# The rotation sum of a grouped attention: computed on POOL instead of VectorE

### What is the reference?

```python
def _rope(x, pos):
    ...
    x1, x2 = jnp.split(x, 2, axis=-1)
    return jnp.concatenate([x1 * cos - x2 * sin, x1 * sin + x2 * cos], axis=-1)
```

### What was edited?

The sum of the cosine and the sine part leaves VectorE's program. POOL does it in its own program, the sum of piece m - 1 after the sine product of piece m, the last one at the end.

```diff
+        def roped_sum(pool, n, m):
+            pool.wait_ge(s_sin, PIECES * n + m + 1)
+            pool.wait_ge(s_cos, PIECES * n + m + 1)
+            pool.tensor_tensor(piece(roped, m), piece(roped, m), piece(swap, m), ALU.add).then_inc(s_rope, 1)
+
         def sines(n):
             for m in range(PIECES):
                 pool.wait_ge(s_sw[m], 32 * n + 32)
                 pool.tensor_tensor(piece(swap, m), piece(swap, m), table(sin, m), ALU.mult).then_inc(s_sin, 1)
+                if m:
+                    roped_sum(pool, n, m - 1)
+            roped_sum(pool, n, PIECES - 1)
...
-        def roped_sum(n, m):
-            dve.wait_ge(s_sin, PIECES * n + m + 1)
-            dve.wait_ge(s_cos, PIECES * n + m + 1)
-            dve.tensor_tensor(piece(roped, m), piece(roped, m), piece(swap, m), ALU.add).then_inc(s_rope, 1)
-
...
         def begin(first):
             for m in range(3):
-                roped_sum(0, m)
-            for m in range(3):
                 low(0, m)
             ahead.vector_stats(dve, B - 1)
             maxima(0, (0,))
-            for m in (3, 4):
-                roped_sum(0, m)
             for m in (3, 4):
                 low(0, m)
             maxima(0, (1, 2))
...
             for m in range(PIECES):
                 cosine(dve, m, nxt.n)
                 pT_low(cur.n, TURNS[m])
-                if m == 3:
-                    roped_sum(nxt.n, 0)
-            roped_sum(nxt.n, 1)
             outputs_low(cur.n, (0,))
-            roped_sum(nxt.n, 2)
             low(nxt.n, 0)
             low(nxt.n, 1)
             outputs_low(cur.n, (1,))
-            roped_sum(nxt.n, 3)
             low(nxt.n, 2)
             outputs_low(cur.n, (2,))
-            roped_sum(nxt.n, 4)
             outputs_low(cur.n, (3,))
             maxima(nxt.n, (0,))
             low(nxt.n, 3)
```

### What did one profiled run look like?

How to read it: one execution, slowest core, us unless ns; L and a number is a source line. 1 busy time by engine, 2 the same in 40 slices (tenths; PEclk the granted TensorE clock), 3 DMA queues, 4 the chain that set the end, 5 groups by cost and what they waited for, 6 DMA issues and landing times. The chain is left out here.

```text
span 1308.5 us, 23029 instructions
## 1 busy us (share of the span) xinstructions
PE 1184.7 (91%) x8188; PEld 1039.8 (79%) x8190; DVE 908.2 (69%) x2550; ACT 742.2 (57%) x1825; POOL 527.8 (40%) x722
## 2 busy tenths in 40 slices
PE   4789579999699999889999999999996999999998
PEld 3666357888588878779999999999895788888887
DVE  7799755745577777678878888788885554444444
ACT  2588343333388878566776677677665433333332
POOL 0566141221165555354665466566443112222221
PEclk9899779999699999889999999999998999999999
DMA  7000111221200000131124213122111233333331
GB/s 296 2 1 2 30 58 44 78 81 41 79 6 1 1 1 2 37 110 38 38 49 126 46 38 109 38 55 56 38 38 33 105 113 113 114 112 101 103 109 61
DMA packets 31809, 81.71 MB, mean 62 GB/s; under 512 B 5448, under 2 KB 9160, under 8 KB 30160
## 3 DMA queue, kind: packets, MB, share of 16 engines
q1 hardware_dynamic: 31696, 80.24, 20.0%
HBM read 60.13 MB, written 1.21 MB: 47 GB/s over the span
## 5 line engine op out<-in xcount | busy, mean ns | idle before, releaser
L1052 POOL TENSOR_TENSOR f_w_lo<-f_stage,f_w_hi 128x768 fp32r<-128x768 f32 x49 | 90.8, 1854 | 327.2 <-ACT f_w_hi L1078 327.2
L1582 POOL TENSOR_TENSOR ga_prob<-ga_prob,ga_rinv 128x128 f32<-128x128 f32 (+1 forms) x256 | 121.3, 507 | 111.8 <-DVE ga_rinv L1714 111.8
L1116 ACT ACTIVATE f_act_hi<-bank 128x512 fp32r<-128x512 f32 x98 | 58.6, 598 | 174.0 <-DVE bank L1216 174.0
L84 PE MATMUL bank<-f_h_hi,f_w_hi 128*128 128x512 f32 x392 | 155.9, 398 | 0.0
L86 PE MATMUL bank<-f_h_hi,f_w_lo 128*128 128x512 f32 x392 | 155.7, 397 | 0.0
L85 PE MATMUL bank<-f_h_lo,f_w_hi 128*128 128x512 f32 x392 | 154.9, 395 | 0.0
L1212 DVE TENSOR_TENSOR f_silu_weighted<-bank,f_wb 128x512 f32<-128x512 f32 x96 | 66.3, 690 | 117.9 <-ACT bank L1108 115.6
L1641 ACT ACTIVATE ga_prob<-ga_prob,ga_nmax 128x128 f32<-128x128 f32 (+1 forms) x256 | 113.7, 445 | 22.5 <-DVE ga_nmax L91 22.5
L1589 POOL TENSOR_TENSOR ga_swap<-ga_swap,ga_sin 128x512 f32<-128x512 f32 (+1 forms) x80 | 96.4, 1212 | 61.3 <-DMA ga_swap<-ga_raw 61.0
L84 PE MATMUL bank<-f_w_hi,f_act_hi 128*128 128x256 f32 x392 | 110.7, 282 | 4.8 <-DVE f_act_lo L1218 4.8
L1218 DVE TENSOR_TENSOR f_act_lo<-bank,f_act_hi 128x512 fp32r<-128x512 f32 x98 | 67.7, 691 | 65.1 <-ACT f_act_hi L1116 65.1
(11 more groups left out here) (337 smaller groups left out, 3902.1 us busy)
## 6 DMA issues: line engine op xcount, KB each, us to landing
f_wb<-f_w_rows SPq DMA_DIRECT2D x40, 512.0 KB, 4.2
f_stage<-in_f_weights SPq DMA_DIRECT2D x49, 384.0 KB, 3.1
ga_swap<-ga_raw SPq DMA_DIRECT2D x128, 128.0 KB, 2.3
ga_stage_w<-in_ga_w SPq DMA_DIRECT2D x4, 1280.0 KB, 5.8
ga_stage_wo<-in_ga_wo SPq DMA_DIRECT2D x4, 1024.0 KB, 7.6
la_wo<-in_la_wo SPq DMA_DIRECT2D x1, 2048.0 KB, 14.8
ga_swap<-ga_raw SPq DMA_DIRECT2D x32, 64.0 KB, 2.0
x<-in_x SPq DMA_DIRECT2D x1, 1024.0 KB, 4.9
```

Of the source, the lines that this page charges most:

```text
L84: pe.matmul(out, ah, bh, start=start, stop=False, skip_group_check=True)
L1052: pool.tensor_tensor(w_lo[j][:], stage[j][:], w_hi[j][:].bitcast(F32), ALU.subtract).then_inc(s_lo, 1)
L1116: act.activation(act_hi[c][:], UP[c][:], ACT.Copy).then_inc(s_ahi, 1)
L1582: pool.tensor_tensor(prob[:, h, cols], prob[:, h, cols], rinv[:, h, t:t + 1].broadcast_to([P, cols.stop - cols.start]), ALU.mult).then_inc ...
```

### What were the times without the change?

| what | value |
|---|---|
| median of 3 runs | 1307.61 us (1307.29 to 1309.44) |
| profiled execution, own time / span | 1310.55 us / 1308.5 us |
| busy over the span: PE, DVE, ACT, POOL | 91%, 69%, 57%, 40% |
| third attention's units on the span | about 532 to 1010 us |
| busy in 700 to 728 us, about one steady step: PE, DVE, ACT, POOL | 27.13, 22.97, 18.93, 13.51 us |
| granted TensorE clock in that stretch | 1.00 (0.88 between 532 and 588 us) |
| the 80 sine products on POOL | 96.4 us, median 1.29 us |
| the 80 sums on VectorE | 0.42 to 3.15 us, median 0.68 us |

### What did the forecast say?

The prediction took TensorE to set the pace in the third attention's steady steps. From 1307.6 us it subtracted 1.0 for the steps and 2.5 for the stage's start, giving 1304.0 us, range 1298.5 to 1310.0.

### What happened to the run time?

The kernel now needs 0.88% more time.

The kernel with the change takes 1320.57 us (median of 4 runs, 1316.67 to 1321.33) against 1307.57 us before; the ratio is 1.0088 with a 95% interval of 1.0069 to 1.0108. The profiled execution took 1321.33 us.

What follows compares the result with a forecast made beforehand.

Steps and rivals of the forecast that it cites:

- The step that failed: In the third attention's steady steps, beside POOL's sums: each T_lo subtraction on VectorE loses at most one POOL instruction.
- TensorE sets the pace: Third attention's steady steps, 588 to 980 us: TensorE's matmuls waited only 9.6 us for the residual and 3.4 for T_lo.
- its waits for T_lo can be won in the steps: Steady steps: of TensorE's waits only the 3.4 us for T_lo can be won, since a freer VectorE doesn't advance the residual.
- 0 to 3: Gain in us over 15 steps, likeliest 1: T_lo's loss nearly cancels the first two heads' sum coming about 1 us earlier.
- The 3.4 us: What TensorE's matmuls waited for T_lo between 588 and 980 us, the only wait winnable in the steps.
- The start of the stage: Grouped attention's start: ScalarE's last T_hi about 1 us earlier, so POOL's split and VectorE's normalisation earlier; 2.5 us, 0 to 5 possible.
- slip in ahead of POOL's split: At the stage's start VectorE may even reach the normalisation before POOL's wo split of 4.55 us, which held it to 4.19.
- The way that was named for the other side: Steps: gapless POOL holds the first heads' T_lo back 1.3 us in each of 15, some 15 us net, 1320 us; slower 0.18.

### Why was the prediction wrong?

The prediction was 1304 us, in a range of 1298.5 to 1310, with 0.55 on faster; the kernel took 1320.57 us against 1307.57.

**Main cause.** In four of fifteen steps POOL held VectorE back for 5.5 to 7.2 us, through four or five POOL instructions in a row, while VectorE stood at the subtraction (T_lo) that the first scores need and that takes 0.41 us alone. With a pause of about 0.1 us on POOL ahead of its sine products and everything else as in the change, no such stall was left and the kernel took 1300.31 us: the stalls cost 20 us, more than the whole loss of 13.

**The step that failed** is "I expect each of the T_lo subtractions to lose at most one POOL instruction". That held in eleven steps; in the other four the first T_lo lost four or five. The step was read from one place where VectorE had got in between the first and the second of three POOL instructions. There POOL had been idle for 4.8 us just before. The four stalled steps follow POOL's weight splits, which make it late: it then goes from scaling or split into sines and sums with no idle moment. Five kernels with the sums on POOL were traced (the change, the change with a pause at each of three places, and one with the sums back on VectorE in the six steps behind splits). Behind runs of 14 or more POOL instructions with no idle moment between them, a unit's first T_lo was kept out by two or more of POOL's next instructions 11 times of 15; behind runs of up to 6, never in 54. A pause as such does not help: placed behind the sums and the split, so that the run stays long, it left four stalls and 1323.72 us.

**The trace before held the warning.** The range of the 80 sums on VectorE, 0.42 to 3.15 us, was in the table ahead of the prediction, and its upper end was passed over. It is this place in the kernel before, POOL and VectorE (start us, us, engine, what, count, and in brackets POOL's idle time before it and what ended it):

```profile
678.86 4.69 POOL L1582 TENSOR_TENSOR ga_prob<-ga_prob,ga_rinv 128x128 f32<-128x128 f32 x10 [0.19 <-DVE ga_rinv L1714]
683.51 4.61 POOL L1576 TENSOR_TENSOR ga_wo_lo<-ga_stage_wo,ga_wo_hi 128x2048 fp32r<-128x2048 f32 x1
688.07 4.49 POOL L1589 TENSOR_TENSOR ga_swap<-ga_swap,ga_sin 128x256 f32<-128x256 f32 x4
689.69 3.15 DVE L1705 TENSOR_TENSOR ga_roped<-ga_roped,ga_swap 128x256 f32<-128x256 f32 x1
693.11 1.26 POOL L1589 TENSOR_TENSOR ga_swap<-ga_swap,ga_sin 128x512 f32<-128x512 f32 x1 [0.56 <-DMA ga_swap<-ga_raw]
```

The sum starts inside the second of four sine products that run without a pause, and it ends after the fourth: it was passed over at two boundaries. Before the change the run ended there, as POOL had to wait 0.56 us for the next piece. The change put a sum behind each sine product, so that the run goes on to just where the critical subtraction waits.

**What one stall costs.** TensorE waits 2.9 to 4.6 us for it, 15.1 us in all; but the four steps took 134.0 us against 110.2 with the pause, 23.8 us more. (The measured times differ by 20 us only; in the two profiled executions 3.8 us of the difference are hidden by an earlier start of the stage, at 527.8 us against 531.5, ahead of anything the change touches.) In these four steps the granted clock was 0.95, 0.90, 0.90 and 0.90, with the pause 1.00. The other 8.7 us are put down to that: 0.91 on the mean over 134 us is worth up to 12 us at the full clock. No run changed the clock alone. Busy time after, by stretch, around one stall (PE, PEld, DVE, ACT, POOL, then the granted clock, the DMA share and GB/s):

```profile
688.00:692.00 4.00, 4.00 (x28) 3.54 (x26) 3.98 (x3) 1.50 (x4) 4.00 (x5) 1.00 1.01 316
692.00:696.00 4.00, 0.00 (x0) 0.00 (x0) 4.00 (x2) 2.52 (x5) 3.68 (x4) 0.89 0.75 315
696.00:700.00 4.00, 3.38 (x16) 3.38 (x17) 4.00 (x10) 1.14 (x4) 0.00 (x0) 0.50 0.01 4
700.00:704.00 4.00, 4.00 (x28) 4.00 (x28) 1.37 (x6) 1.19 (x6) 0.00 (x0) 0.76 0.00 0
704.00:708.00 4.00, 3.31 (x29) 3.11 (x27) 2.31 (x14) 2.01 (x9) 1.76 (x4) 1.00 0.00 0
```

TensorE idles through the second stretch, and when its work comes the clock is granted at 0.50, the lower level of 1.2 GHz, for the 4 us that follow, and at 0.76 on the mean of the 4 us after that. In the kernel with the pause the clock stayed at 1.00 through the same stretches.

**The other steps of the prediction.** That TensorE sets the pace and that its waits for T_lo can be won in the steps was right in kind and sized too small. With the sums on POOL everywhere and the pause, the kernel took 1300.31 us; with the sums on POOL in the first unit alone, 1305.41. Without stalls the steps are thus worth 5.1 us (3.6 over 14 steps of the two profiled executions), not 0 to 3. The 3.4 us counted the waits of matmuls. TensorE's weight loads waited for T_lo too, and the trace before had that; the first line is before, 588 to 980 us, the second with the pause (us in total, times, longest). Part of that may be the same time as the matmuls' waits, and how much of the gain it makes was not measured.

```profile
PEld bank L84 <- DVE ga_T_lo L1709: 6.4, 13, 1.2
PEld bank L84 <- DVE ga_T_lo L1716: 0.2, 1, 0.2
```

The start of the stage was to give 2.5 us by an earlier normalisation on VectorE, and the sums on POOL in the first unit alone gave 2.4 us. The size holds, but in part by luck. The normalisation did not slip in ahead of POOL's split (4.20 us for its two instructions, 4.19 before); it came earlier with it, and the first scores behind it came 1.4 us earlier, counted from the stage's first cosine product. The other 1.0 us came behind those scores, where the granted clock in the next 10 us was 0.85 instead of 0.75 (0.83 to 0.85 in the six traces with the first unit's sums on POOL, 0.75 in the one trace before). That gain was not in the prediction, and whether it follows from the earlier scores is not shown.

**The way that was named for the other side**, 1320 us by a T_lo held back 1.3 us in each of 15 steps, met the time by luck and not by its mechanism. Against the kernel with the pause eleven steps lost nothing and four lost 4.7 to 6.6 us. Nor do its own terms come to 1320: 15 times 1.3 less the 2.5 us of the start is 17 us, so 1324.6 us.

The Trainium skill, page "SBUF — State Buffer", section "Who interferes with whom", says that a VectorE instruction with two SBUF inputs contends with a GpSimd (POOL) instruction that reads SBUF, that the port pair they share is an exclusive lock, and that the order of issue decides who blocks. The contention agrees with the traces: T_lo's 0.41 us became 1.24 in the kernel with the pause and up to 7.25 after the change. The order, as far as the start times in a trace show it, agrees behind short runs only: after the change, at 688.72 us, VectorE's subtraction was there before five POOL instructions that all went ahead of it, for 7.24 us.

**Left open** is what in a long run keeps VectorE out, and why it got in behind 4 of 15 such runs, some of the same length and in the same kernel. The point at which it comes does not tell them apart: with a pause in the middle of the scaling, behind runs of 14, it came 0.90 and 0.88 us into the same sine product, was kept out the first time and got in the second.

### What carries over to other kernels?

Before work goes from VectorE to POOL, look for the VectorE instructions with both inputs in SBUF that stand behind it on the critical path, and for places where POOL comes to them without a pause; price them by the worst stall in the trace (here 3.15 us, in plain sight), not by the median. If POOL must carry the work, try a wait on its own last instruction ahead of it: 0.1 us of pause was worth 20 us here. A stall can cost more than TensorE's wait: here four steps lost 23.8 us with 15.1 us of waiting, and the granted clock was lower behind each of the four.

### What did the hardware show that was not expected?

POOL and VectorE did not take turns by a fixed rule. Behind up to 6 POOL instructions in a row without an idle moment, VectorE's first T_lo of a unit got in at the next boundary each time (54 of 54), and from then on the two alternated, POOL's instructions growing from 1.30 to 1.74 us. Behind 14 to 25 in a row it was kept out for all that POOL had left in 11 of 15. In the steps that stalled, an idle moment of 0.08 to 0.13 us on POOL, some 4 to 6 us ahead of T_lo, was enough to end it. What a wait of TensorE costs in clock varied too: behind the wait at the start of the stage (5.97 us before, 5.04 with the sums on POOL in the first unit alone) the granted clock was 0.75 and 0.85 over the next 10 us, and behind four waits for T_lo of 2.9 to 3.0 us, in three traces, the clock fell three times and the fourth time not.
